# Four-layer graph network: adjacency load and attention preparation merged into one program

## What was changed

The two programs become one. The small weights and then `x` are loaded first, in four groups, and the adjacency follows; the gated layer's weights still come after the third tile. POOL casts every tile once, to fp8 rows. PE turns these fp8 rows by a matmul with the identity into four f32 banks, of which ACT copies out one half and DVE the other. Normalisation, turns of `x`, s sums, weight products and features are placed at given tiles of this loop. The degrees are no longer summed by ACT but by POOL, with a tree of additions over `a_rows`, after the features. The sixteen small loads of the vector `a` become four and eight copies on DVE. In the mean layer the steps that prepare the gated weights move on DVE and ACT behind the outputs. The core of the diff:

```diff
-    hx = c.view(F, [NT, HX], F32)
-    s_rep = c.view(F + 18 * KB, [2, N], F32)
-    s_rows = c.view(F + 34 * KB, [N], F32)
+    hx = c.view(F + 17 * KB, [NT, HX], F32)
+    s_rep = c.view(F, [2, N], F32)
+    s_rows = c.view(AT_SP, [N], F32)
+    STAGES = 3
+    stage = c.view(F + 36 * KB, [STAGES, N], I32)
+    a_rows = c.view(AT_A, [NT, N], F8)
+    adj = dram["adj"].rearrange("(t p) j -> t p j", p=P)
...
+    counts, counted = c.view(W + 8 * KB, [N // 2], F16), c.view(W + 10 * KB, [NT, 32], F16)
...
-    nodes = NodeValues(c, "n0", F + 18 * KB)
+    nodes = NodeStream(c, "n0", F + 18 * KB)
     split = Split(c, "w0", w32, whi, wlo)
+    weights = S.weights = GatedWeights(c, S)
...
+    TURNS_AT = {2: 0, 3: 1, 4: 2, 6: 3}
+    S_AT = {7: 0, 8: 1, 9: 2, 10: 3}
+    FEATURES_AT = {10: (0, 1), 11: (2, 3, 4, 5), 12: (6, 7, 8, 9), 13: (10, 11, 12, 13), 14: (14, 15)}
...
+            for h in range(4):
+                sp.dma_start(a_rep[HD * h:HD * (h + 1), :], dram["L0_a"]).then_inc(a_loaded, 16)
+            x_dram = dram["x"].rearrange("(t p) f -> p t f", p=P)
+            for g in range(NT // 4):
+                sp.dma_start(x[:, 4 * g:4 * g + 4, :], x_dram[:, 4 * g:4 * g + 4, :]).then_inc(x_loaded[g], 16)
+            for t in range(NT):
+                if t == STAGES:
+                    weights.sync(sp)
+                if t >= STAGES:
+                    sp.wait_ge(rows_cast, t - STAGES + 1)
+                sp.dma_start(stage[:, t % STAGES, :], adj[t]).then_inc(adj_loaded[t % STAGES], 16)
+            sp.wait_ge(weights.m_kept, 12)
+            sp.dma_start(S.raw_dram, weights.raw).then_inc(spilled, 16)
...
+            def turn(t):
+                pe.wait_ge(rows_cast, t + 1)
+                for half, kept in enumerate((cols_act, cols_dve)):
+                    if t:
+                        pe.wait_ge(kept, t)
+                    for k in range(NT // 2):
+                        at = P * (NT // 2 * half + k)
+                        last = nc.tensor.matmul(banks_of(half)[:, k, :], a_rows[:, t, at:at + P], c.ident[:, :],
+                                                start=True, stop=True)
+                    last.then_inc(turned, 1)
+
...
+            pe.wait_ge(ident_made, 1)
+            products = weights.tensor(pe)
+            for t in range(NT):
+                turn(t)
+                if t == 2:
+                    pe.wait_ge(w_made, 3)
+                if t in TURNS_AT:
+                    nodes.turns(pe, TURNS_AT[t])
+                if t in S_AT:
+                    s_chunk(S_AT[t])
+                if 5 <= t < 10:
+                    next(products, None)
+                for n in FEATURES_AT.get(t, ()):
+                    features(n)
+
+            pe.wait_ge(cols_act, NT)
+            pe.wait_ge(cols_dve, NT)
...
+            def keep_columns(t):
+                dve.wait_ge(turned, 2 * t + 2)
+                nc.vector.tensor_copy(columns(t, 1), banks_of(1), saturate=False).then_inc(cols_dve, 1)
...
+            nodes.begin(dve)
+            prepared = prepare()
+            next(prepared)
+            stats(0)
+            next(prepared)
+            nodes.lows(dve, 0)
+            for _ in prepared:
+                pass
+            products = weights.vector(dve)
+            for t in range(NT):
+                keep_columns(t)
+                if t in TURNS_AT:
+                    nodes.keeps(dve, TURNS_AT[t], 1)
+                if t in (0, 2, 4):
+                    stats(t // 2 + 1)
+                if t in (1, 3, 5):
+                    nodes.lows(dve, t // 2 + 1)
+                if 5 <= t < 10:
+                    next(products, None)
+                if t == 9:
+                    nc.vector.memset(ones, 1.0).then_inc(ones_made, 1)
+                for n in FEATURES_AT.get(t, ()):
+                    features(n)
...
+            for t in range(NT):
+                pool.wait_ge(adj_loaded[t % STAGES], 16 * (t // STAGES + 1))
+                nc.gpsimd.tensor_copy(a_rows[:, t, :], stage[:, t % STAGES, :], saturate=False).then_inc(rows_cast, 1)
...
+            pool.wait_ge(h_kept, NT)
+            for t in range(NT):
+                n = N // 2
+                link(nc.gpsimd.tensor_tensor(counts[:, 0:n], a_rows[:, t, 0:n], a_rows[:, t, n:N], ALU.add))
+                while n > 32:
+                    n //= 2
+                    to = counts[:, 0:n] if n > 32 else counted[:, t, :]
+                    link(nc.gpsimd.tensor_tensor(to, counts[:, 0:n], counts[:, n:2 * n], ALU.add))
+            n = 16
+            while n:
+                to = counted[:, :, 0:n] if n > 1 else S.degree[:, :].unsqueeze(2)
+                made = nc.gpsimd.tensor_tensor(to, counted[:, :, 0:n], counted[:, :, n:2 * n], ALU.add)
+                n //= 2
+                if n:
+                    link(made)
+            made.then_inc(deg_summed, 1)
...
+            def keep_columns(t):
+                act.wait_ge(turned, 2 * t + 1)
+                nc.scalar.activation(columns(t, 0), banks_of(0), ACT.Copy, saturate=False).then_inc(cols_act, 1)
...
+            nodes.deviation(act, 0)
+            nodes.highs(act, 0)
+            split.scalar(act)
             act.wait_ge(w_made, 3)
-            act.wait_ge(spilled, 16)
-            for j in range(NC):
-                act.wait_ge(s_summed, j + 1)
-                nc.scalar.activation(s_rows[0:H, j * CH:(j + 1) * CH], c.psum[0:H, 4 + j % 2, :], ACT.Identity,
-                                     bias=s_bias[0:H, :], scale=split.unscale[0:H, :]).then_inc(s_kept, 1)
+            for t in range(NT):
+                keep_columns(t)
+                if t in TURNS_AT:
+                    nodes.keeps(act, TURNS_AT[t], 0)
+                if t in (0, 2, 4):
+                    nodes.deviation(act, t // 2 + 1)
+                    nodes.highs(act, t // 2 + 1)
+                if t in S_AT:
+                    s_chunk(S_AT[t])
...
         steps = parts.vector(dve)
         low_parts(0)
         low_parts(1)
-        next(steps)
         outputs(0)
         stream.stats(dve, 0, x_made)
         stream.lows(dve, 0)
         low_parts(2)
         stream.keeps(dve, 0, 1)
-        next(steps)
         outputs(1)
-        next(steps)
         stream.stats(dve, 1, x_made)
         stream.lows(dve, 1)
         outputs(2)
@@ -1155,9 +1182,10 @@
         outputs(3)
         stream.stats(dve, 3, x_made)
         stream.lows(dve, 3)
+        next(steps)
+        stream.keeps(dve, 2, 1)
         for _ in steps:
             pass
-        stream.keeps(dve, 2, 1)
         stream.keeps(dve, 3, 1)
 
     def gpsimd(pool):
@@ -1190,9 +1218,9 @@
         stream.keeps(act, 1, 0)
         stream.deviation(act, 3)
         stream.highs(act, 3)
+        stream.keeps(act, 2, 0)
         act.wait_ge(summed, FT * NC)
         parts.scalar(act)
-        stream.keeps(act, 2, 0)
         stream.keeps(act, 3, 0)
 
     after = Shared()
...
-                    if n >= 3:
-                        pe.wait_ge(self.m_kept, n - 2)
+                    if n >= 2:
+                        pe.wait_ge(self.m_kept, n - 1)
                     for o in range(FT):
-                        mm = nc.tensor.matmul(c.psum[:, 4 + n % 3, 0:D], self.io[:, m, o, k * P:(k + 1) * P],
+                        mm = nc.tensor.matmul(c.psum[:, 4 + n % 2, 0:D], self.io[:, m, o, k * P:(k + 1) * P],
                                               self.wg[:, FT * m + o, g * D:(g + 1) * D], start=(o == 0), stop=(o == FT - 1))
                     mm.then_inc(self.m_made, 1)
                     n += 1
...
-        layers = [load_phase, attention_layer, mean_and_gated_layers, hard_attention_layer]
+        layers = [load_and_attention_layer, mean_and_gated_layers, hard_attention_layer]
...
```

More of the change, by code:

```diff
@@ L122 @@
 PARTS_BYTES = 22528
[L125 to L227, removed]
@@ L363, in begin, with stats @@
         self.link = Chain(dve, self.chain_dve)
-    def stats(self, dve, g, x_made):
+    def stats(self, dve, g, x_made=None):
         nc = self.nc
@@ L370, in stats @@
         for t in tiles:
-            dve.wait_ge(x_made, t + 1)
+            if x_made is not None:
+                dve.wait_ge(x_made, t + 1)
             nc.vector.bn_stats(self.stats_of[:, t, :], self.x[:, t, :]).then_inc(self.stats_ready, 1)
@@ L490, in bc, with load_and_attention_layer @@
     return ap.unsqueeze(axis + 1).broadcast_to([P] + shape)
-def attention_layer(c, S):
+def load_and_attention_layer(c, S):
     nc, dram = c.nc, c.dram
@@ L527, in attention_layer @@
     b_col = c.view(W + 11 * KB, [FT], F32)
+    counts, counted = c.view(W + 8 * KB, [N // 2], F16), c.view(W + 10 * KB, [NT, 32], F16)
+    a_rep = c.view(W + 11 * KB + 16, [2], F32)
     mean_h = c.view(W + 11 * KB + 64, [H, V], F32)
@@ L536, in attention_layer @@
     empty = c.view(q + 128, [NT], F32)
-    s_bias = c.view(q + 192, [1], F32)
+    s_bias = c.view(W + 11 * KB + 32, [1], F32)
     peak = c.view(q + 196, [H + 1], F32)
@@ L548, in attention_layer @@
```

(125 more changed lines are left out.)

## The program it belongs to

```python
# layer 0: graph attention, 8 heads of 32
h = (x @ W_w.T + W_b).reshape(n, H, D)
s_src, s_dst = einsum('bhd,d->bh', h, a_src), einsum('bhd,d->bh', h, a_dst)
e = leaky_relu(s_src[:, None, :] + s_dst[None, :, :], 0.2)
e = where(adj[:, :, None] == 0, -1e9, e)
out = elu(einsum('ijh,jhd->ihd', softmax(e, axis=1), h))
# layer 1: mean of neighbours
deg = sum(adj > 0, axis=1)
out = relu(concat([x @ W_self + b_self, (adj @ x / max(deg, 1)) @ W_nb + b_nb]) @ W_comb + b_comb)
# layer 2: gated graph network, five steps
a_in, a_out = A @ (state @ in_W.T + in_b), A.T @ (state @ out_W.T + out_b)
r, z = sigmoid([a_in, a_out, state] @ r_W.T + r_b), sigmoid([a_in, a_out, state] @ z_W.T + z_b)
state = (1 - z) * state + z * tanh([a_in, a_out, r * state] @ h_W.T + h_b)
out = tanh(state @ o1_W.T + o1_b) @ o2_W.T + o2_b
# layer 3: attention whose weights are 1/H at the row maximum and 0 elsewhere
```

## Baseline

| | us |
|---|---|
| median of 3 executions | 1984.29 (1978.41 to 1984.95) |
| profiled execution, its own time | 1976.03 |
| its span in the trace | 1973.6 |
| busy: PE / DVE / ACT / POOL | 1708.5 / 1147.4 / 813.5 / 655.4 |
| mean granted TensorE clock | 0.952 |
| DMA: moved, read from HBM | 89.91 MB, 36.06 MB |

### Its profile

One profiled execution on the slowest core, in us unless ns is written; L12 is line 12 of the kernel. 1 busy time (PEld: TensorE's weight loads), 2 busy tenths in 40 slices (PEclk: granted clock), 3 DMA queues, 4 the chain that ended last, 5 costly groups with the idle time before them and its releaser, 6 DMA issues. The chain is left out here.

```text
span 1973.6 us, 32823 instructions
## 1 busy us (share of the span) xinstructions
PE 1708.5 (87%) x13088; PEld 929.9 (47%) x13088; DVE 1147.4 (58%) x1891; ACT 813.5 (41%) x786; POOL 655.4 (33%) x393
## 2 busy tenths in 40 slices
PE   6379899588899999999999999999999566676665
PEld 5369898245444444444444444444444333333333
DVE  5679987846433342335233513342335669999998
ACT  6559984402211121112111211121112257888887
POOL 2000000000155563558255905592557201232221
PEclk9589999799999999999999999999999878999999
DMA  7411110110000110011001000010000035655555
GB/s 301 171 45 45 46 46 2 36 48 22 4 1 1 22 23 1 1 22 22 1 0 22 11 12 1 3 30 11 0 1 1 17 70 113 116 110 112 112 115 106
DMA packets 187554, 89.91 MB, mean 46 GB/s; under 512 B 173722, under 2 KB 181530, under 8 KB 184092
## 3 DMA queue, kind: packets, MB, share of 16 engines
q1 hardware_dynamic: 187428, 88.07, 18.2%
HBM read 36.06 MB, written 3.74 MB: 20 GB/s over the span
## 5 line engine op out<-in xcount | busy, mean ns | idle before, releaser
L981 PE MATMUL psum<-arena 128*128 128x512 fp8e4 x2816 | 613.8, 379 | 8.9 <-DVE arena L1528 7.5
L1431 PE MATMUL psum<-arena 128*128 128x512 f16 x2160 | 469.9, 379 | 3.5 <-ACT arena L1653 3.5
L981 PEld LDWEIGHTS psum<-arena 128*128 128x128 f16 x2816 | 275.0, 98 | 342.5 <-issue 13.8
L1629 POOL TENSOR_SCALAR arena<-arena,uv 128x512 f32<-128x512 f16 x120 | 213.0, 1775 | 505.2 <-DVE psum L1537 453.9
L1431 PEld LDWEIGHTS psum<-arena 128*128 128x128 f16 x2160 | 211.1, 98 | 259.2 <-issue 6.1
L1990 DVE CUSTOM_DVE_ANT_0 arena<-psum,arena 128x1024 f32<-128x1024 f32 x256 | 302.0, 1251 | 2.3 <-issue 1.5
L2076 ACT ACTIVATE arena<-arena 128x2048 fp8e4<-128x2048 f32 x128 | 249.1, 1993 | 45.3 <-DVE arena L1990 45.3
L1528 DVE SCALAR_TENSOR_TENSOR arena<-psum,arena 128x512 f16<-128x512 f32 x80 | 55.2, 690 | 364.0 <-ACT arena L1644 364.0
L1890 PE MATMUL psum<-arena 128*128 128x512 f16 x512 | 160.3, 397 | 102.1 <-DVE arena L1990 95.9
L1653 ACT ACTIVATE arena<-psum,arena,scales 128x512 f32<-128x512 f32 x120 | 92.9, 777 | 362.4 <-DVE psum L1537 362.4
L1537 DVE TENSOR_TENSOR psum<-psum,arena 128x512 f32<-128x512 f32 x120 | 83.1, 696 | 272.1 <-PE psum L1431 201.3
(11 more groups left out here) (196 smaller groups left out, 1575.6 us busy)
## 6 DMA issues: line engine op xcount, KB each, us to landing
arena<-in_adj_dram SPq DMA_DIRECT2D x16, 1024.0 KB, 6.0
arena<-s_rows_dram SPq DMA_DIRECT2D x8, 1024.0 KB, 4.8
arena<-arena SPq DMA_DIRECT2D x48, 128.0 KB, 2.3
arena<-arena SPq DMA_TRANSPOSE x192, 3.0
arena<-in_x_dram SPq DMA_DIRECT2D x1, 2048.0 KB, 10.4
out_dram<-arena SPq DMA_DIRECT2D x16, 128.0 KB, 2.1
arena<-in_L_WgT_dram SPq DMA_DIRECT2D x1, 1536.0 KB, 12.4
raw_dram<-arena SPq DMA_DIRECT2D x1, 1536.0 KB, 5.8
```

The lines of the kernel that those rows point to most:

```text
L981: mm = nc.tensor.matmul(c.psum[:, bank, :], values[:, j, k * P:(k + 1) * P], moving[b // FT][:, j, chunk * CH:(chunk + 1) * CH], start=(j ...
L1431: mm = nc.tensor.matmul(bank, mp[b][:, k, g * P:(g + 1) * P], mov, start=(first and n == 1), stop=(last and n == total))
L1629: nc.gpsimd.tensor_scalar(share, deg_in[:, chunk], uv[:, g:g + 1], None, ALU.mult).then_inc(parts_made, 1)
```

## On the chip

Change in run time: +0.65%.

| | before | after |
|---|---|---|
| median of 10 executions each, before timed again beside after, us | 1977.61 | 1991.45 |
| ratio | | 1.0065, 95% interval 1.0053 to 1.0078 |
| span of the profiled execution, us | 1973.6 | 1987.4 |
| busy POOL / DVE, us | 655.4 / 1147.4 | 827.1 / 1195.9 |

A forecast was written before the change was run, and what follows sets the result against it. It took ACT's casts to pace loading, then engines waiting for each other; merged, loading would run at the DMA rate. 1984 - 51 (preparation) - 6 (mean layer) + 3 (POOL's degree sums) = 1930 us, range 1914 to 1949.

The forecast's parts named there:

- 51 us less for the preparation: Loading to features: the last peak reduction at 75 us instead of 125.9, minus 51 us.
- 6 us less for the mean layer: Mean layer: DVE's preparation of the gated weights moves behind the last outputs, covered by neighbour sums, minus 6 us.
- 3 us more for the degree sums on POOL: Head (attention) loop: POOL's degree sums run beside busy ACT and DVE, allowed plus 3 us.
- The prediction's own way to a time that is not faster: Loop and merged order: POOL sums slow DVE, engines queue, 30 us back each, 1990 us; within 0.3% 0.02, slower 0.02.
- the last peak reduction at 75 us: End of the preparation: likeliest place of the last peak reduction, 75 us instead of 125.9.
- the forecast landing: Loading: about 21.5 MB at 362 GB/s take 59 us from about 3 us, last tile near 63 us.
- PE's sum: Preparation: 16 features at the low clock and the turns of tiles 10 to 15, ending near 82 us.
- ACT, which was said to pace the loading: Old kernel's first program: ACT casts each tile to f16, most to fp8 (1.89 us); loading ends at 70.7 us.
- an end that PE sets (82 us): Preparation: rival in which PE's features and turns end it near 82 us; no chance of its own given.

## Looking back

### Why the prediction was wrong

The prediction had 51 us less for the preparation (loading, normalisation and features, up to the last peak reduction), 6 us less for the mean layer and 3 us more for the degree sums on POOL beside the head loop: 1930 us from 1984. Measured were 1991.45 us against 1977.61. In the traces the kernel grew by 13.8 us where a gain of 54 us was forecast. Of these 68 us, 37 lie in the preparation and 28 in the head loop.

**The main cause of the loss is the tree of additions that sums the degrees on POOL.** The prediction allowed 3 us for it, without working out how long it would run; this is the first failed step. The tree ran from 122.9 us to about 282 us, and in that time it held up DVE, which had been busy 169 of the loop's 199 us and was now busy 155.4 of 155.7 us. The head loop grew from 199.0 to 229.6 us. With the tree alone left out the kernel took 1959.54 us instead of 1991.45; with the same tree added to the old kernel the loop grew from 199.0 to 231.2 us and the ratio to the kernel before was 1.0166. So the tree turned a gain of 1.1% into a loss of 0.65%.

**The mechanisms were named, their sizes were not believed.** The prediction's own way to a time that is not faster was that POOL's sums slow DVE's marks and edges (its two longest groups in the loop) and that the merged order queues the engines, 30 us each, together 1990 us. That is nearly what came, 28 and 37 us; but it was given a few per cent and no working. On DVE the two-input edge operation went from 1219 to 1689 ns, the one-input mark from 1280 to 1841, a tiny operation of 32 elements from 192 to 822, while the eviction, a reduction from PSUM, stayed at 554 to 562. The operations on 2048 and on 32 elements grew by about the same, 561 and 630 ns, so they wait for something whole and do not run at a lower rate; beside a cast on POOL, a multiplication of 128x4 elements took 1.64 instead of 0.16 us and ended with the cast, and with the casts moved to ACT it took 0.16 us again. The Trainium skill's page "SBUF — State Buffer", section "SBUF: two separate sides", says that DVE and GpSimd share one pair of SBUF ports by an exclusive lock, held for a whole instruction, and that DVE asks for it in a 2-port mode, or with two SBUF inputs when the GpSimd instruction reads SBUF. The trace agrees, with 1.64 us up to the end of the cast, 822 against 192 ns for the small operation of the loop, and an unchanged reduction from PSUM. Reading SBUF alone is not what makes DVE wait: a reciprocal beside the same cast kept its 0.17 us. Which mode DVE's single-input operations ran in no trace here shows.

**The gain of the merged preparation was put at 51 us and was 14.** The prediction expected the last peak reduction at 75 us; it came at 111.95 us instead of 125.90. Loading itself did what was expected: the last cast started at 64.1 us, the forecast landing was 63. The second failed step is that the new end was taken from separate sums, one for each engine, and that PE's sum was too small.

- The products of the gated weights were missing from PE's sum. Left out, the reduction came at 92.99 us, so they are 19 of the missing 37 us. Moved four tiles earlier they still cost 12 of the 19: 104.80 us. They had not been free in the old kernel either. PE was busy 20.00 us of the stretch from 20 to 40 us, and ACT, which was said to pace the loading, only 12.19; it then waited 5.3 us for PE in one go. What they cost there was not run.
- The other 18 us (92.99 against 75) lie in PE's work from tile 7 on. The fixed order makes two phases in series. From 20 to 60 us DVE is busy 33 of 40 us and PE 18; then PE is busy 38 of 40 us and DVE 18. Without products the first phase ends with tile 7 at 64.6 us, about when the loading is done, and PE needs 26 us more. The prediction had an end that PE sets (82 us) as a rival and took 75 us as the likeliest.
- POOL's casts did lengthen DVE's work, by 9.1 us in two groups, but with the casts on ACT the reduction moved only 0.6 us and the time was 1989.41 us. What exactly sets the length of the first phase, DVE's sum or the waits of each engine for the next one's tile, stays open.

**The mean layer was about right.** Forecast was a gain of 6 us for moving the weight preparation behind the outputs. PE's wait for DVE's outputs fell from 8.7 to 1.0 us. From the start of the mean layer's statistics to the first matrix product of the gated steps the trace has 189.4 us before and 185.9 us after; the four other runs with the new order have 184.1 to 184.3 us, the old kernel with the tree 193.3. Against the one trace of the kernel before that is a gain of 3.5 to 5.3 us. The move was not run alone.

### What to carry to other kernels

Before work goes to POOL "because it is idle", work out how long it will run from its own durations, and look what DVE does in that time: where DVE reads SBUF and is close to full, POOL's time is taken from DVE, and here 160 us of POOL cost 31. Look also at what the work costs where it is. In the kernel before, the degrees came with ACT's f16 casts, which took 1.89 to 1.91 us like a cast without a sum, and reading the sum took 0.19 us a tile. When two programs are merged, list all that the first one did beside its main work, and add it to the engine that will be the last one in the merged order. The longest engine sum is only a lower bound; with a fixed order, look for phases that different engines pace, since their lengths add.

### What the runs showed of the hardware

The wait was mutual: POOL's addition of 1024 elements took 1.99 us for the first tile, before the loop's first matmul, and 2.86 to 2.97 for 11 of the 15 later ones:

```profile
122.86 1.99 POOL L890 TENSOR_TENSOR arena<-arena 128x1024 f16<-128x1024 fp8e4 x1 [6.92 <-issue]
124.93 6.66 POOL L894 TENSOR_TENSOR arena<-arena 128x512 f16<-128x512 f16 x5
...
189.98 2.97 POOL L890 TENSOR_TENSOR arena<-arena 128x1024 f16<-128x1024 fp8e4 x1
```

The five halvings that follow, from 512 elements down to 32, take 5.0 to 7.6 us a tile. Over the 16 tiles that is 108 us against 43 us for the first additions, although they write fewer elements: short operations in a chain were the larger part of POOL's time.

The granted clock fell in the preparation. In the changed kernel it was 0.95 from 20 to 40 us and 0.59 from 40 to 60 us, near the lower level of 1.2 GHz, after PE had been busy 8 of 20 us. One product of 12 matmuls took 2.81 us at 1.00 and 4.50 us at 0.61, behind a pause in the run with the casts on ACT, so work that is placed behind a gap can lose what an earlier start gave it.

It fell also while the trace counts PE as busy without a pause. The stretches ahead of, in and behind the 48 one-column matmuls of the bias vectors in the changed kernel (columns as before) have the clock at 1.00, 0.77 and 0.50:

```profile
79.70:82.00 2.30, 2.30 (x23) 1.32 (x21) 1.63 (x2) 1.02 (x1) 0.00 (x0) 1.00 0.40 171
82.10:88.90 6.80, 6.80 (x49) 6.80 (x49) 0.00 (x0) 0.77 (x1) 0.00 (x0) 0.77 0.43 176
89.00:90.80 1.80, 1.80 (x18) 1.60 (x19) 0.31 (x2) 0.78 (x1) 0.00 (x0) 0.50 0.00 0
```

The turn of a tile took 1.06 us before them and 1.87 us behind them, and the kernel before shows the same around its bias vectors (1.00, 0.92, 0.50; 1.06 and 1.87 us). A part of what the products cost is thus paid by the work behind them.
